# One wait per rank, not one per chunk, ahead of the gathers of a mixture-of-experts kernel

**Profiler page.** How to read it: one execution, slowest core, us unless ns; L and a number is a source line. 1 busy time by engine, 2 the same in 40 slices (tenths; PEclk the granted TensorE clock), 3 DMA queues, 4 the chain that set the end, 5 groups by cost and what they waited for, 6 DMA issues and landing times.

```text
span 370.7 us, 8189 instructions
## 1 busy us (share of the span) xinstructions
PE 266.2 (72%) x1431; PEld 215.1 (58%) x1432; DVE 267.4 (72%) x639; ACT 168.4 (45%) x407; POOL 166.8 (45%) x164
## 2 busy tenths in 40 slices
PE   0101479979929499999999997788899899894000
PEld 0001165444728388888888886676787788684000
DVE  4799779996436268777887875574778688687962
ACT  1071542410116256666666664454566576573000
POOL 5015410427778787771000000266224746658882
PEclk9999999998998879999999999898999999999555
DMA  7999960003978479898768686898949898866234
GB/s 230 406 429 424 427 268 3 0 0 120 330 201 285 158 250 332 248 302 264 229 179 269 182 275 210 266 297 264 284 148 272 276 289 256 254 180 192 79 93 136
DMA packets 49242, 86.24 MB, mean 233 GB/s; under 512 B 5676, under 2 KB 38220, under 8 KB 47180
## 3 DMA queue, kind: packets, MB, share of 16 engines
q1 hardware_dynamic: 18652, 41.10, 32.8%
q10 hardware_dynamic: 24432, 26.12, 22.5%
q0 software_dynamic: 6144, 18.88, 15.6%
HBM read 46.07 MB, written 40.01 MB: 232 GB/s over the span
## 4 chain that ended last, share of the span: by engine, by line
PE 30%; DMA 16%; issue 13%; DVE 10%; POOL 9%; SPq 3%; POOLq 3%; ACTq 1%; ACT 1%; DVEq 0%
PE bank L1093 12%; PE bank L1132 11%; DMA rows<-xs 7%; POOL xs L476 6%; PE bank L1118 3%; DMA d_ring<-w_down 3%; DMA early_c<-w_gu 3%; PE bank L1087 3%; POOLq L488 2%; POOL xw L492 2%; SPq L360 1%; SPq L363 1%; DVE gtop L777 1%; DMA ys<-y 1%; DMA xw<-ys,yidx 1%
## 5 line engine op out<-in xcount | busy, mean ns | idle before, releaser
L1132 PE MATMUL bank<-d_ring,early_c 88*128 x336 | 92.7, 399 | 6.2 <-ACT early_c L593 5.4
L476 POOL DMA_INDIRECT xs<-xw,sidx x64 | 67.3, 1052 | 24.2 <-issue 22.9
L307 DVE TENSOR_TENSOR gu_lo<-early_c,gu_hi 128x704 fp32r<-128x704 f32 x87 | 77.0, 885 | 1.2 <-ACT gu_hi L303 0.6
L1132 PEld LDWEIGHTS bank<-d_ring,early_c 88*128 88x128 f32 x336 | 59.6, 196 | 19.1 <-issue 12.9
L303 ACT ACTIVATE gu_hi<-early_c 128x704 fp32r x87 | 68.0, 782 | 6.0 <-issue 6.0
L492 POOL DMA_INDIRECT early<-ys,yidx x24 | 25.4, 1059 | 96.9 <-DMA ys<-y 84.9
L928 DVE TENSOR_SCALAR y<-bank,rows 128x256 f32<-128x256 f32 x84 | 40.6, 483 | 32.3 <-PE bank L1132 30.1
L1093 PE MATMUL bank<-gu_hi,r_hi 128*128 128x352 f32 x170 | 62.9, 370 | 0.9 <-DVE r_lo L313 0.9
L1093 PE MATMUL bank<-gu_hi,r_lo 128*128 128x352 f32 x170 | 56.1, 330 | 0.0
L593 ACT ACTIVATE early_c<-bank 88x256 f32<-88x256 f32 x84 | 31.9, 380 | 52.8 <-PE bank L1118 38.8
L1093 PE MATMUL bank<-gu_lo,r_hi 128*128 128x352 f32 x170 | 55.8, 328 | 0.0
(11 more groups left out here) (198 smaller groups left out, 292.3 us busy)
## 6 DMA issues: line engine op xcount, KB each, us to landing
ys<-late SPq DMA_DIRECT2D x16, 1024.0 KB, 23.3
rows<-xs ACTq DMA_DIRECT2D x89, 160.0 KB, 3.8
early_c<-w_gu SPq DMA_DIRECT2D x37, 352.0 KB, 4.3
ys<-y ACTq DMA_DIRECT2D x22, 512.0 KB, 4.2
d_ring<-w_down SPq DMA_DIRECT2D x36, 176.0 KB
xc<-x SPq DMA_DIRECT2D x2, 512.0 KB, 4.0
xc<-ctx_kn SPq DMA_DIRECT2D x1, 1024.0 KB, 9.5
xs<-xw,sidx POOLq DMA_INDIRECT x64
```

Source lines behind the costliest of these rows:

```text
L307: v.tensor_tensor(gu_lo[:, b:b + 1, :], gu_ring[:, bass.ds(nth % R, 1), :], gu_hi[:, b:b + 1, :].bitcast(fp32), ALU.subtract).then_inc(glo ...
L476: pool.indirect_dma_start(out=xs, out_offset=bass.IndirectOffsetOnAxis(ap=sidx[:, c, at:at + 1], axis=0), in_=xw[:, c, :], in_offset=None, ...
L1132: ins = pe.matmul(OB[b][:, 0:H], iT[:, b, s, :], d_ring[:, place, s, :], start=(s == 0), stop=(s == 1))
```

**Old kernel.**

- time, median of three: 370.7 us
- time of the profiled execution: 372.64 us
- span of the profile: 370.7 us
- PE busy: 266.2 us (72%)
- DVE busy: 267.4 us (72%)
- ACT busy: 168.4 us (45%)
- POOL busy: 166.8 us (45%)

**Computes.**

```python
x = x + xattn(layernorm(x), ctx)                 # x: (4, 256, 256) -> 1024 tokens
h = layernorm(x)
scores = sigmoid(h @ gate_w.T)
choice = scores + e_bias                         # 8 groups of 8 experts, the best 4 groups stay
topk_idx = top_k(masked(choice), 8)
cw = scatter(2.5 * scores[topk_idx] / scores[topk_idx].sum())
for Wg, Wu, Wd, w in experts:                    # 64 experts, inner width 176
    y += ((silu(h @ Wg.T) * (h @ Wu.T)) @ Wd.T) * w[:, None]
out = x + y + shared_expert(h)
```

**Modification.** The table of counts shrinks from one entry per chunk and rank to one per rank: VectorE takes a maximum over the chunks first (`rank_top`), the turn and the row product on TensorE go over 8 instead of 64 columns, and GpSimd loads, waits and signals once per rank, ahead of the rank's first gather. Gathers, their order and everything else stay.

```diff
-        top_col = sb("top_col", [C * TOPK, 1])
-        rank_quads = sb("rank_quads", [1, C * TOPK])
-        rank_tab = sb("rank_tab", [1, C, TOPK], i32)
+        rank_top = sb("rank_top", [P, TOPK])
+        top_col = sb("top_col", [TOPK, 1])
+        rank_quads = sb("rank_quads", [1, TOPK])
+        rank_tab = sb("rank_tab", [1, TOPK], i32)
...
             for k in range(TOPK):
                 at = TOPK - 1 - k
+                stored = pool.value_load(rank_tab[0:1, at:at + 1], min_val=64, max_val=16 * QUADS + 64)
+                pool.wait_ge(y_st, stored)
+                pool.sem_inc(pool_go, 1)
                 for c in range(C):
-                    stored = pool.value_load(rank_tab[0:1, c, at:at + 1], min_val=64, max_val=16 * QUADS + 64)
-                    pool.wait_ge(y_st, stored)
-                    pool.sem_inc(pool_go, 1)
                     arrived = back_in[k] if k < TOPK - 1 else final_in[c // CL]
                     pool.indirect_dma_start(
...
             v.tensor_scalar(yidx[:, :, :], yos8[:, :, :], QROWS - 1.0, None, ALU.add).then_inc(home_ok, 1)
+            v.tensor_reduce(rank_top[:, :], yos8[:, :, :].rearrange("p c k -> p k c"), X, ALU.max).then_inc(top_ok, 1)
...
-            v.tensor_reduce(top_col[:, :], bank[0][0:C * TOPK, TURN:TURN + P], X, ALU.max).then_inc(max_ok, 1)
+            v.tensor_reduce(top_col[:, :], bank[0][0:TOPK, TURN:TURN + P], X, ALU.max).then_inc(max_ok, 1)
...
-                pe.wait_ge(home_ok, 1)
-                pe.transpose(bank[0][0:C * TOPK, TURN:TURN + P], yos8[:, :, :].rearrange("p c k -> p (c k)"), ident[:, :]).then_inc(top_ps, 1)
+                pe.wait_ge(top_ok, 1)
+                pe.transpose(bank[0][0:TOPK, TURN:TURN + P], rank_top[:, :], ident[:, :]).then_inc(top_ps, 1)
...
-                pe.matmul(bank[0][0:1, TOP_ROW:TOP_ROW + C * TOPK], top_col[:, :], ident[0:C * TOPK, 0:C * TOPK], start=True, stop=True).then_inc(max_ps, 1)
+                pe.matmul(bank[0][0:1, TOP_ROW:TOP_ROW + TOPK], top_col[:, :], ident[0:TOPK, 0:TOPK], start=True, stop=True).then_inc(max_ps, 1)
```

More of the change, by code:

```diff
@@ L232, in xattn_moe_kernel @@
         final_in = [sem(f"final_in{a}") for a in range(LAST)]
-        top_ps, max_ok, max_ps, ranks_ok = (sem(n) for n in ("top_ps", "max_ok", "max_ps", "ranks_ok"))
+        top_ok, top_ps, max_ok, max_ps, ranks_ok = (sem(n) for n in ("top_ok", "top_ps", "max_ok", "max_ps", "ranks_ok"))
         y_sum, done = sem("y_sum"), sem("done")
@@ L889, in _ @@
             v.wait_ge(top_ps, 1)
-            v.tensor_reduce(top_col[:, :], bank[0][0:C * TOPK, TURN:TURN + P], X, ALU.max).then_inc(max_ok, 1)
+            v.tensor_reduce(top_col[:, :], bank[0][0:TOPK, TURN:TURN + P], X, ALU.max).then_inc(max_ok, 1)
             vector_out(v, 2)
             v.wait_ge(max_ps, 1)
-            step(v.tensor_scalar(rank_quads[:, :], bank[0][0:1, TOP_ROW:TOP_ROW + C * TOPK], 1.0 / QROWS, -(QROWS + 1) / (2.0 * QROWS), ALU.mult, ALU.add))
+            step(v.tensor_scalar(rank_quads[:, :], bank[0][0:1, TOP_ROW:TOP_ROW + TOPK], 1.0 / QROWS, -(QROWS + 1) / (2.0 * QROWS), ALU.mult, ALU.add))
             vector_out(v, 3)
@@ L897, in _ @@
             settle()
-            v.tensor_scalar(rank_tab[:, :, :].rearrange("p c k -> p (c k)"), rank_quads[:, :], 16.0, 64.0, ALU.mult, ALU.add).then_inc(ranks_ok, 1)
+            v.tensor_scalar(rank_tab[:, :], rank_quads[:, :], 16.0, 64.0, ALU.mult, ALU.add).then_inc(ranks_ok, 1)
             first_nths = four_registers(v, "v_first_nth")
```

**Estimate beforehand.** The prediction took GpSimd's gathers to bound the kernel's end, with TensorE's loop over at about 341 us. It summed 370.7 + 3.9 (sixth rank's lag) - 0.2 (loads) = 374.4 us, range 370 to 379.5.

**Effect.** The kernel now needs 1.0% more time.

| | before | after |
|---|---|---|
| median of 20 runs | 369.58 us (365.32 to 376.32) | 372.35 us (368.80 to 379.19) |
| ratio, after over before | | 1.0104, 95% interval 1.0074 to 1.0134 |
| profiled execution: time / span | 372.64 / 370.7 us | 372.2 / 370.1 us |
| issue of the last store of `y` | 340.51 us | 335.88 us |
| from there to the end of the span | 30.2 us | 34.2 us |

The change makes the kernel about 1% slower. The two profiled executions differ by only 0.6 us in span, since that of before was 3 us over its kernel's median. What they do show is where the time sits, and the last two lines of the table carry that: the tail behind the last store has grown by 4.0 us.

The account below looks back on a forecast made before the run.

Parts of the forecast that it names:

- The removed loads bring almost nothing: GpSimd's last eleven gathers: removing 56 of 64 register loads and waits, 0.04 us each, saves under 0.5 us; 0.2 in the sum.
- The third rank starts 7.9 us late, and that is absorbed: GpSimd's third rank starts whole near 288.31, not 274.68, six gathers later; 24 gathers end about 321.5 us, before the next gate.
- the way to the other side: Third rank's early gathers leave TensorE's loop at 274 to 282 us; some 7 us wait lost, gates 5 us earlier, end near 369.
- The sixth rank is the one that costs, three gathers: GpSimd's sixth rank: three gathers from 319.50 to 322.13 move to 326.81 behind one gate, with no idle time afterwards.
- 3.9 us: The lag at the end from the sixth rank's three held-back gathers: 3 x 1.31 us.
- The gathers beside VectorE's long adds cost the same: VectorE's long adds begin at 340.85 us either way; gathers beside them take 2.02 us, and that extra hardly changes.

**Why the forecast of 374.4 us was right, and which of its steps were not.**

**The main cause.** The kernel is slower because GpSimd's last ranks start late and GpSimd then never catches up. Each gather takes it at least 1.32 us (1.01 busy, 0.30 idle), and behind the fifth rank's first gather there are 31 more that never wait for a store. With one wait for each rank, the fifth rank's eight gathers waited for the store that only its later chunks need: they began at 312.50 us, 4.7 us behind the issue of that store, where in the kernel before the first began behind the store ahead of it. From the last store's issue to the end of the kernel it then took 34.2 us, not 30.2. With chunk waits back on ranks five and six alone the time fell back to 368.73 us, ratio 1.0003; with one wait on the fifth rank alone it was 374.47 us against 369.6 of the kernel before, ratio 1.0181, and the stretch was the same, 34.3 us.

**"The removed loads bring almost nothing": held.** With all 56 loads and waits put back beside the rank's gates the kernel took 372.52 us against 372.35, and gathers still came every 1.32 us. The 0.2 us that the sum takes off for the loads is below what these runs can tell from nothing.

**"The third rank starts 7.9 us late, and that is absorbed": it was absorbed, but was less late, and that is not all that its gate does.** The third rank started whole at 284.37 us, not 288.31, and its last gather came 4.7 us later than before (294.81 against 290.11). GpSimd had caught up before the fifth, with 5.45 us idle. But the six gathers it held back had run beside TensorE's loop. Without them a stretch of two quads took 19.3 to 19.6 us in the traces of four kernels, against 20.9 to 21.7 in the four with them. I had this only as the way to the other side, with a whole wait of 7 us lost and gates 5 us earlier; it is about 1.8 us (means 19.4 and 21.2), as a load of 7 us covers mostly time in which TensorE has work: TensorE stood still for it for 1.5 to 2.4 us. The times do not show that this reaches the end: with one wait on the third rank alone the kernel took 368.75 us, ratio 1.0005.

**"The sixth rank is the one that costs, three gathers": failed.** It is the fifth rank's gate that acts. The forecast let the third, fourth and fifth ranks run as 24 gathers without a wait up to the sixth. I judged the fifth from its first gather and saw GpSimd run on through the rank in the kernel before; I did not ask which store its later gathers need. The sixth rank's wait binds if it stands alone: GpSimd then sat 8.00 us idle before it, the stretch behind the last store was 32.0 us and the kernel took 375.2 us in four runs. But behind a late fifth rank it finds its store there, with the usual 0.30 us idle at 323.57. The two waits do not add.

**"3.9 us": the size came out near by luck.** Three gathers held back in the sixth rank are 3.9 us. What happened is 5.3 us: the three gathers and 1.4 us more, because the sixth rank began 6.36 us behind its store's issue, where in the kernel before the fourth gather came 4.97 us behind it. Against that stand 1.3 us by which fewer gathers ran long between there and the end (what their rows have over 1.01 us and over the gap of 0.30 us adds up to 2.4 us before and 1.0 after, outside the long adds). 5.3 - 1.3 = 4.0 us, the growth of the tail. The total was helped by its base too: the 370.7 us it starts from was a median of three runs, and 20 runs gave 369.58.

**"The gathers beside VectorE's long adds cost the same": held.** The gathers that ran at 2.01 to 3.02 us, not 1.01, cost 8.07 us extra before and 8.08 after.

**The balance.** +4.0 us of tail and -1.8 us in the loop make +2.2 us; measured were 2.8 us by the medians and 3.8 us by the ratio. The 0.6 to 1.6 us between lie within what single traces of this kernel differ by, and no run attributes them. The -1.8 us is a difference of traces, not of times, and a second stretch of the loop, from the 18th to the 20th store, may be about 1 us shorter where the fifth rank waits once, which would widen the gap. So the tail is accounted for, the sum of the whole is not closed.

**What to carry to other kernels.**

Where a queue of equal transfers runs to the end without idle time, a coarser wait at or behind the last real idle gap moves the end, here by less than the lag it made: 5.3 us of lag made the tail 4.0 us longer, and three gathers held back in the sixth rank alone, 3.9 us, made it 1.8 us longer. So find that gap first, and ask of each group which event its last member needs, not its first. A wait made coarser well ahead of that gap was free here (368.75 us, ratio 1.0005, with the third rank's alone), and it can take transfers out of the way of a loop that waits for its own loads. Register loads and waits taken off such a queue brought nothing that could be measured (372.52 against 372.35 us) where the engine's own 1.32 us per transfer set the pace.

**What the runs showed of the hardware.**

Gathers slow down in steps, by what VectorE does when they start. Beside the long adds one gather comes for each add: adds of 2.31 us, gathers every 2.32 to 2.33 us. The same rule explains the scattered gathers of 1.6 us in the loop. VectorE and GpSimd of the kernel before:

```profile
332.53 0.42 DVE L313 TENSOR_TENSOR r_lo<-bank,r_hi 128x256 fp32r<-128x256 f32 x1
332.91 0.34 DVE L320 TENSOR_TENSOR early_t<-early_t,bank 128x176 f32<-128x176 f32 x1
...
334.07 0.88 DVE L307 TENSOR_TENSOR gu_lo<-early_c,gu_hi 128x704 fp32r<-128x704 f32 x1
...
336.34 0.93 DVE L307 TENSOR_TENSOR gu_lo<-early_c,gu_hi 128x704 fp32r<-128x704 f32 x1
...
338.93 0.88 DVE L307 TENSOR_TENSOR gu_lo<-early_c,gu_hi 128x704 fp32r<-128x704 f32 x1
340.85 6.94 DVE L937 TENSOR_TENSOR x<-x,early 128x2048 f32<-128x2048 f32 x3 [1.04 <-issue]
```

```profile
332.92 1.01 POOL L492 DMA_INDIRECT late<-ys,yidx  x1 [0.30 <-issue]
334.24 1.60 POOL L492 DMA_INDIRECT s_int<-ys,yidx  x1 [0.30 <-issue]
336.35 1.02 POOL L492 DMA_INDIRECT s_int<-ys,yidx  x1 [0.51 <-issue]
...
338.99 1.71 POOL L492 DMA_INDIRECT s_int<-ys,yidx  x1 [0.30 <-issue]
341.00 3.02 POOL L492 DMA_INDIRECT s_int<-ys,yidx  x1 [0.30 <-issue]
344.32 2.02 POOL L492 DMA_INDIRECT s_int<-ys,yidx  x1 [0.30 <-DMA ys<-y]
```

The gather of 334.24 ends at 335.84, 0.89 us behind the end of the subtraction that had begun before it (334.95); that of 338.99 ends at 340.70, 0.89 us behind 339.81; that of 341.00 ends at 344.02, 0.86 us behind the end of the first add (three in 6.94 us, so 343.16). The one at 332.92 takes 1.01, though it starts inside operations with one input in PSUM (`bank`, at 332.53 and 332.91). The one at 336.35 starts 0.01 us behind a subtraction with both inputs in SBUF and takes 1.02; there it is VectorE's operation that lasts longer, 0.93 and not 0.88 us.

The same holds in all eight traces, from 262 us to the long adds. Sixty gathers start 0.03 to 0.68 us into such a subtraction, and each ends 0.87 to 0.90 us behind its end. Ten start at most 0.03 us into one, and 22 in its last 0.11 us; they take 1.01 or 1.02 us. No gather outside these subtractions takes over 1.05 us. So in these traces a gather that starts inside a VectorE operation with two SBUF inputs waits for its end and then takes about 0.88 us, unless the two start within 0.03 us of each other. No run took the adds away, so the cause rests on these coincidences of times. The Trainium skill, "SBUF — State Buffer", section "Who interferes with whom", says that a VectorE instruction with two SBUF inputs contends with a GpSimd instruction that reads SBUF, and its section "SBUF: two separate sides" calls the shared ports an exclusive lock; the ends 0.86 to 0.89 us behind VectorE's agree with a lock, and not with a shared rate.

GpSimd's gathers also hold up TensorE's loop, which waits for row loads of another queue: where six gathers ran at 272 to 283 us, two quads took 20.9 to 21.7 us, and TensorE stood still for rows for 1.5 to 2.4 us; where they did not, two quads took 19.3 to 19.6 us, without that wait. These are eight traces, four of each kind. The Trainium skill, "DMA: Bandwidth & Descriptors", section "Queues, rings and completion order", says that each DMA engine takes turns between the queues with work for it; the load of 7.06 us in the chain fits that, and no run here shows the turns themselves.
